# Five element products of a recurrent step, formed on GpSimd a step behind the scans

**Trace summary.** The page is one execution under the profiler, slowest core; times in us unless marked ns, Lnnn a source line. Parts: engine busy times, 40 slices in busy tenths (PEclk is TensorE's granted clock), DMA queues, the critical chain, the costliest instruction groups (busy, mean ns, idle before and its releaser), DMA issues.

```text
span 2265.3 us, 32795 instructions; the slowest of 8 cores (2248.6 to 2265.3 us)
## 1 busy us (share of the span) xinstructions
PE 1742.3 (77%) x10292; PEld 873.8 (39%) x10488; DVE 1138.3 (50%) x1722; ACT 919.1 (41%) x1671; POOL 406.0 (18%) x428
## 2 busy tenths in 40 slices
PE   4574657546777768898999995777675799898998
PEld 2232322213444444343444442444444344343443
DVE  6987868624666664323223212566667234343423
ACT  6777775634556662202021101565665221212120
POOL 2111101114232211010100004332220102020211
PEclk9786877668999998899999997899998899999999
DMA  9301111283444265420111044244436903021111
GB/s 187 68 19 65 57 47 47 82 199 69 109 94 105 69 138 126 86 84 29 66 46 42 34 103 100 57 104 103 99 76 131 188 8 103 28 91 41 61 33 56
DMA packets 82075, 183.98 MB, mean 81 GB/s; under 512 B 6130, under 2 KB 27122, under 8 KB 81908
## 3 DMA queue, kind: packets, MB, share of 16 engines
q0 software_dynamic: 38080, 59.87, 17.5%
q1 hardware_dynamic: 43828, 122.01, 15.9%
HBM read 195.58 MB, written 46.15 MB: 107 GB/s over the span
## 4 chain that ended last, share of the span: by engine, by line
PE 57%; DVE 15%; ACT 10%; issue 9%; DMA 6%; SPq 1%; POOL 1%; DVEq 1%; ACTq 0%; POOLq 0%
PE by_l L751 13%; PE bg_l L721 12%; PE ba_l L721 12%; PE psa_l L483 7%; DVE MX_l L1017 3%; DMA YL_l<-yb 3%; PE psa_l L535 2%; PE psa_l L557 2%; PE pr L389 2%; DVE SS_l L1003 2%; ACT PTB_l L1408 2%; PE psa_l L614 2%; PE psa_l L490 2%; PE po L404 1%; DVE BS L765 1%
## 5 line engine op out<-in xcount | busy, mean ns | idle before, releaser
L721 PE MATMUL bg_l<-HB_l,W1G_l 128*128 128x512 bf16 x1378 | 339.7, 387 | 51.6 <-DVE HACT_l L1153 49.8
L1153 DVE SCALAR_TENSOR_TENSOR HACT_l<-ba_l,SMW,GE_l 128x512 bf16<-128x512 f32 x176 | 132.1, 751 | 446.9 <-PE ba_l L721 384.3
L721 PE MATMUL ba_l<-HB_l,W1G_l 128*128 128x512 bf16 x1382 | 333.1, 381 | 1.4
L1481 ACT ACTIVATE GE_l<-bg_l,SMW 128x512 bf16<-128x512 f32 x176 | 121.0, 687 | 522.6 <-PE bg_l L721 520.7
L751 PE MATMUL by_l<-W2P_l,HACT_l 128*128 128x512 bf16 x1376 | 305.3, 379 | 1.7
L721 PEld LDWEIGHTS bg_l<-HB_l,W1G_l 128*128 128x128 bf16 x1408 | 139.0, 99 | 226.1 <-issue 68.7
L1396 ACT ACTIVATE PRB_l<-psa_l,MX_l 128x640 bf16<-128x640 f32 (+4 forms) x256 | 184.4, 724 | 70.8 <-DVE MX_l L1017 63.2
L1017 DVE TENSOR_REDUCE MX_l<-psa_l 128x2 f32<-128x1280 f32 (+4 forms) x128 | 169.3, 1322 | 77.2 <-PE psa_l L540 54.3
L721 PEld LDWEIGHTS ba_l<-HB_l,W1G_l 128*128 128x128 bf16 x1408 | 138.7, 99 | 169.5 <-issue 6.0
L751 PEld LDWEIGHTS by_l<-W2P_l,HACT_l 128*128 128x128 bf16 x1408 | 137.3, 98 | 163.3
L483 PE MATMUL psa_l<-WQKV_l,HQ_l 128*128 128x512 bf16 x720 | 190.7, 415 | 11.3 <-DVE HQ_l L963 4.9
(11 more groups left out here) (148 smaller groups left out, 2441.3 us busy)
## 6 DMA issues: line engine op xcount, KB each, us to landing
W1G_l<-w1i POOLq DMA_DIRECT2D x10, 2048.0 KB, 16.5
YR_l<-ya SPq DMA_DIRECT2D x32, 512.0 KB, 3.6
yb<-YR_l SPq DMA_DIRECT2D x32, 512.0 KB, 3.5
YL_l<-yb SPq DMA_DIRECT2D x64, 256.0 KB, 4.9
YS_l<-yb SPq DMA_DIRECT2D x32, 512.0 KB, 3.4
W2P_l<-w2p POOLq DMA_DIRECT2D x10, 1024.0 KB, 33.4
XB<-x SPq DMA_DIRECT2D x16, 512.0 KB, 4.4
ya<-Z SPq DMA_DIRECT2D x16, 512.0 KB, 2.8
```

Of the source, the lines that this page charges most:

```text
L721: i = pe.matmul(bank[:], R.W1G[j // 4][:, kc, s_ % 8 * 128: s_ % 8 * 128 + 128], R.HB[:, kc, :], start=(kc == 0), stop=(kc == CH - 1))
L1153: v.scalar_tensor_tensor(R.HACT[:, j, :], R.BA[jp][:], smw(f"b1i{l}")[:, 2 * j:2 * j + 1], R.GE[:, jp, :], ALU.add, ALU.mult).then_inc(dve ...
L1481: s.activation(R.GE[:, jp, :], R.BG[jp][:], AF.Gelu, bias=smw(f"b1i{l}")[:, 2 * j + 1:2 * j + 2]).then_inc(act_done.sem, act_done.tick("ge ...
```

**Starting point.**

| what | value |
|---|---|
| time, median of 3 runs | 2266.02 us (2265.45 to 2282.13) |
| profiled execution | 2266.85 us, span of its slowest core 2265.3 us |
| spans of the 8 cores | 2248.6 to 2265.3 us |
| busy over the span | PE 1742.3 us, DVE 1138.3, ACT 919.1, POOL 406.0 |

**Computes.**

```python
xk = x * time_mix_k + x_prev * (1.0 - time_mix_k)      # xv, xr likewise
k = jnp.einsum('bth,oh->bto', xk, W_k)
v = jnp.einsum('bth,oh->bto', xv, W_v)
r = _sigmoid(jnp.einsum('bth,oh->bto', xr, W_r))

def step(carry, kv):
    aa, bb, pp = carry
    k_t, v_t = kv
    ww = u + k_t
    p = jnp.maximum(pp, ww)
    e1 = jnp.exp(pp - p)
    e2 = jnp.exp(ww - p)
    wkv_t = (e1 * aa + e2 * v_t) / (e1 * bb + e2 + 1e-09)
    ww2 = w + pp
    p2 = jnp.maximum(ww2, k_t)
    e1b = jnp.exp(ww2 - p2)
    e2b = jnp.exp(k_t - p2)
    return ((e1b * aa + e2b * v_t, e1b * bb + e2b, p2), wkv_t)

out = jnp.einsum('bth,oh->bto', r * wkv, W_o)
x = x + _layernorm(out)
```

**Modification.** The five products move from VectorE to GpSimd, into a buffer OG of their own, in steps 0 to 14; step 15 keeps them on VectorE. GpSimd forms `AA - v` behind the scan AA and the carry copies of its step (`result1_g`), and the other four in the next step, ahead of that step's `n2`, `nz`, `n1` (`result2_g`, `result3_g`). Waits that named VectorE's products now name GpSimd's; the AA scan also waits for the copy `bo` and for `AA - v` of the step before. The carry copies are placed anew. To make room for OG, the scratch tile ZJ goes and the square in `y0_s` is written to X1T, with the wait for X1T's store moved ahead of it.

```diff
         AA = fsb("AA", [128, 2, FT + 2], BF16)
         UN = fsb("UN", [128, 2, FT], BF16)
+        OG = fsb("OG", [128, 2, FT], BF16)
         QD = fsb("QD", [128, 2, FT], F32)
...
         MV2 = fsb("MV2", [128, 2, 4], F32)
         MV3 = fsb("MV3", [128, 2, 4], F32)
-        ZJ = fsb("ZJ", [128, D], BF16)
         PK = front.enter_context(nc.psum_tensor("pk", [128, 2048], F32))
...
             return xa_in[t % 2], 16 * (t // 2 if t < 4 else t // 2 - 1)
 
+        def out_at(e, nm, ps):
+            d = dve_done if ps == NPS - 1 else pool_done
+            e.wait_ge(d.sem, d.at(nm, ps))
+
         def kpair(ps, j):
...
         def out_pe(pe, g):
             bb, tc = g // 4, g % 4
-            pe.wait_ge(dve_done.sem, dve_done.at("wk", 4 * bb + 3))
+            out_at(pe, "wk", 4 * bb + 3)
             if g == 0:
...
             v.wait_ge(act_done.sem, act_done.at("e2", ps))
             if ps:
-                v.wait_ge(pool_done.sem, pool_done.at("bo", ps - 1))
-                v.wait_ge(dve_done.sem, dve_done.at("nm", ps - 1))
+                v.wait_ge(pool_done.sem, pool_done.at("bq", ps - 1))
+                v.wait_ge(dve_done.sem, dve_done.at("qd", ps - 1))
             for j in range(2):
...
             v.wait_ge(act_done.sem, act_done.at("vt", ps, 1))
             if ps:
-                v.wait_ge(dve_done.sem, dve_done.at("wk", ps - 1))
+                v.wait_ge(dve_done.sem, dve_done.at("aa", ps - 1, 1))
             v.tensor_tensor(UN[:], E2[:], VT[:, k], ALU.mult
...
                                    ).then_inc(dve_done.sem, dve_done.tick("qd", ps))
             v.wait_ge(dve_done.sem, dve_done.at("un", ps))
+            if ps:
+                v.wait_ge(pool_done.sem, pool_done.at("bo", ps - 1))
+                v.wait_ge(pool_done.sem, pool_done.at("av", ps - 1))
             for j in range(2):
...
                                      CAA[:, oc:oc + 1], ALU.mult, ALU.add
                                      ).then_inc(dve_done.sem, dve_done.tick("aa", ps, j))
+
+        def result_v(v, ps):
+            p, k = ps % 4, ps % 2
             v.wait_ge(pool_done.sem, pool_done.at("ai", ps))
...
                 if 0 <= g < NT:
                     ln2_v(v, g)
-                if 1 <= ps <= NPS:
+                if ps == NPS:
                     wkv_v(v, ps - 1)
...
                 if ps < NPS:
                     state_v(v, ps)
+                if ps == NPS - 1:
+                    result_v(v, ps)
                 if last:
...
             k = ps % 2
             if ps >= 2:
-                s.wait_ge(dve_done.sem, dve_done.at("nm", ps - 2))
+                s.wait_ge(pool_done.sem, pool_done.at("nm", ps - 2))
             for j in range(2):
...
                              ).then_inc(act_done.sem, act_done.tick("vt", ps, j))
             if ps >= 2:
-                s.wait_ge(dve_done.sem, dve_done.at("wk", ps - 2))
+                s.wait_ge(pool_done.sem, pool_done.at("wk", ps - 2))
             for j in range(2):
...
         def sg_s(s, ps):
             p, k = ps % 4, ps % 2
+            if ps >= 2:
+                s.wait_ge(pool_done.sem, pool_done.at("sv", ps - 2))
             s.wait_ge(dve_done.sem, dve_done.at("dd", ps))
...
             s.wait_ge(act_done.sem, act_done.at("lq", ps))
             if ps:
-                s.wait_ge(dve_done.sem, dve_done.at("nq", ps - 1))
+                s.wait_ge(pool_done.sem, pool_done.at("nq", ps - 1))
             s.activation(RQ[:], QD[:], AF.Exp, scale=-1.0
...
             if g:
                 s.wait_ge(act_done.sem, act_done.at("sz", g - 1))
-            s.activation(ZJ[:], Z[:, g % 2, :], AF.Square, bias=MV3[:, g % 2, 0:1],
+            if g >= 2:
+                s.wait_ge(x1_out[g % 2], 16 * (g // 2))
+            s.activation(X1T[:, g % 2, :], Z[:, g % 2, :], AF.Square, bias=MV3[:, g % 2, 0:1],
                          accum_out=MV3[:, g % 2, 1:2]
...
             s.activation(MV3[:, g % 2, 2:3], MV3[:, g % 2, 2:3], AF.Exp, scale=-0.5
                          ).then_inc(act_done.sem, act_done.tick("r3", g))
-            if g >= 2:
-                s.wait_ge(x1_out[g % 2], 16 * (g // 2))
             s.activation(X1T[:, g % 2, :], Z[:, g % 2, :], AF.Identity,
...
 
         def carry_g(g, ps):
-            p = ps % 4
-            cs = slice(2 * p, 2 * p + 2)
+            cs = slice(2 * (ps % 4), 2 * (ps % 4) + 2)
             if ps:
...
             g.tensor_copy(PP[:, :, 0:1], CPP[:, cs].unsqueeze(2)
                           ).then_inc(pool_done.sem, pool_done.tick("pi", ps))
+            if ps:
+                g.wait_ge(dve_done.sem, dve_done.at("qd", ps - 1))
+            g.tensor_copy(BB[:, :, 1:2], CBB[:, cs].unsqueeze(2)
+                          ).then_inc(pool_done.sem, pool_done.tick("bi", ps))
+
+        def carry1_g(g, ps):
+            cs = slice(2 * (ps % 4), 2 * (ps % 4) + 2)
+            if ps:
+                g.wait_ge(pool_done.sem, pool_done.at("av", ps - 1))
+            g.tensor_copy(AA[:, :, 1:2], CAA[:, cs].unsqueeze(2)
+                          ).then_inc(pool_done.sem, pool_done.tick("ai", ps))
             g.wait_ge(dve_done.sem, dve_done.at("pp", ps, 1))
-            g.wait_ge(pool_done.sem, pool_done.at("pi", ps))
+            g.wait_ge(pool_done.sem, pool_done.at("ai", ps))
             g.tensor_copy(CPP[:, cs].unsqueeze(2), PP[:, :, FT:FT + 1]
                           ).then_inc(pool_done.sem, pool_done.tick("po", ps))
-            if ps:
-                g.wait_ge(dve_done.sem, dve_done.at("nm", ps - 1))
-            g.tensor_copy(BB[:, :, 1:2], CBB[:, cs].unsqueeze(2)
-                          ).then_inc(pool_done.sem, pool_done.tick("bi", ps))
-            g.tensor_copy(AA[:, :, 1:2], CAA[:, cs].unsqueeze(2)
-                          ).then_inc(pool_done.sem, pool_done.tick("ai", ps))
 
...
             cs = slice(2 * (ps % 4), 2 * (ps % 4) + 2)
             g.wait_ge(dve_done.sem, dve_done.at("bb", ps, 1))
-            g.wait_ge(pool_done.sem, pool_done.at("ai", ps))
+            g.wait_ge(pool_done.sem, pool_done.n)
             g.tensor_copy(CBB[:, cs].unsqueeze(2), BB[:, :, FT + 1:FT + 2]
...
             g.tensor_copy(CAA[:, cs].unsqueeze(2), AA[:, :, FT + 1:FT + 2]
                           ).then_inc(pool_done.sem, pool_done.tick("bo", ps))
+
+        def result1_g(g, ps):
+            k = ps % 2
+            g.wait_ge(pool_done.sem, pool_done.n)
+            g.wait_ge(dve_done.sem, dve_done.at("aa", ps, 1))
+            g.wait_ge(act_done.sem, act_done.at("vt", ps, 1))
+            g.tensor_tensor(OG[:], AA[:, :, 1:FT + 1], VT[:, k], ALU.subtract
+                            ).then_inc(pool_done.sem, pool_done.tick("av", ps))
+
+        def result2_g(g, ps):
+            k = ps % 2
+            g.wait_ge(pool_done.sem, pool_done.n)
+            g.wait_ge(act_done.sem, act_done.at("sg", ps, 1))
+            g.tensor_tensor(OG[:], OG[:], SG[:, k], ALU.mult
+                            ).then_inc(pool_done.sem, pool_done.tick("sv", ps))
+            g.wait_ge(pool_done.sem, pool_done.at("sv", ps))
+            g.tensor_tensor(OG[:], OG[:], VT[:, k], ALU.add
+                            ).then_inc(pool_done.sem, pool_done.tick("nm", ps))
+
+        def result3_g(g, ps):
+            b, p, k = ps // 4, ps % 4, ps % 2
+            g.wait_ge(act_done.sem, act_done.at("rq", ps))
+            g.wait_ge(pool_done.sem, pool_done.n)
+            g.tensor_tensor(OG[:], OG[:], RQ[:], ALU.mult
+                            ).then_inc(pool_done.sem, pool_done.tick("nq", ps))
+            g.wait_ge(pool_done.sem, pool_done.at("nq", ps))
+            g.wait_ge(act_done.sem, act_done.at("rg", ps, 1))
+            if b >= 2:
+                g.wait_ge(pe_done.sem, pe_done.at("o", 4 * (b - 2) + 3, 1))
+            g.tensor_tensor(WKVR[:, b % 2, 2 * p:2 * p + 2, :], OG[:], RG[:, k], ALU.mult
+                            ).then_inc(pool_done.sem, pool_done.tick("wk", ps))
 
...
             for ps in range(NPS + 6):
                 q = ps - 6
+                if ps == 0:
+                    carry_g(g, 0)
                 if ps < NPS:
-                    carry_g(g, ps)
+                    carry1_g(g, ps)
+                if 1 <= ps < NPS:
+                    result2_g(g, ps - 1)
+                    result3_g(g, ps - 1)
+                if ps < NPS:
+                    g.wait_ge(pool_done.sem, pool_done.n)
                 if 0 <= q < NT:
...
                 if ps < NPS:
                     carry2_g(g, ps)
+                    if ps + 1 < NPS:
+                        carry_g(g, ps + 1)
+                        result1_g(g, ps)
                 elif ps == NPS:
                     g.wait_ge(pe_done.sem, pe_done.at("r", NPS - 1, 1))
                     g.wait_ge(dve_done.sem, dve_done.at("mix", 2, NF - 1))
```

**Outcome.** Slower: a run takes 2.1% more time than it did.

The changed kernel took 2319.51 us (2315.76 to 2323.08) against 2266.02 us, each the median of three runs; the ratio of the means is 1.0212, 95% interval 1.0139 to 1.0286, so it is slower by about 50 us. All times here go by runs in which no die ran at a lower clock than the other; half of the changed kernel's runs are left out for that.

The account below looks back on a forecast made before the run. VectorE was taken to bound the earlier recurrent steps, ScalarE's scaling the mixing steps and a loop through TensorE the last six. 2266 us, less 10 gained on VectorE's path, plus 2 given back, made 2258 us, range 2238 to 2285.

Parts of the forecast that it names:

- what is given back: Recurrent steps: four GpSimd products end just ahead of the tiny norm operations ScalarE waits for; 1 or 2 us lost.
- strongest way to the other side: Recurrent steps: GpSimd and VectorE operations hold each other up, 2 to 3 us a step, 2300 us; slower by over 1% 0.16.
- a one-element norm operation of GpSimd: Sign in the profile before: it took 1.78 us beside the BB scan, so GpSimd's long operations might stretch likewise.
- The term for the gain: VectorE loses 3.9 us x 15 = 58 us of busy time; about 10 us on the path, in the first nine steps.
- the last six steps: End of the recurrent steps: TensorE's loop binds, none of the five products lies in it, so no gain there.
- Size of a product: On GpSimd: 1.9 us each from the nearest row, 128x1024 to bf16; about 9.5 us in a step of 20 to 24 us.
- the forecast's reading: Recurrent steps: VectorE sets the pace around 160 us, ScalarE's scaling binds in the mixing steps, TensorE's loop in the last six.

Follow-up runs that it names:

- e1b, e2b: Not a run but a name in the kernel's code: the operations E and DP give the exponents of it and its pair.

**Why the prediction was wrong.**

The prediction was 2258 us, with a range of 2238 to 2285: 10 us gained on VectorE's path, 2 us given back because GpSimd's small norm operations would come late. The kernel took 2319.51 us.

**The main cause.** While GpSimd ran its products, VectorE's four tensor-scalar operations E and DP (the exponents of `e1b` and `e2b`, formed behind the PP scan from DD, the difference of PP and k) could not run. They took 1.93 us each instead of 0.48, 5.8 us a step, 87 us over 15 steps, and the last step began 42 us later. With the same products on GpSimd but E and DP read from PSUM instead of SBUF, they took 0.75 us each, the last step began 43 us earlier than in the change, and the kernel took 2270.96 us. That the products alone do it, without the moved waits and carry copies, was shown the other way round: five such products added to the kernel before, for nothing, made it 90 us slower (2354.69 us, one run).

**The step that failed: what is given back.** The forecast gave back 1 or 2 us for late norm operations and kept the hold out of the sum. Against the changed kernel with its products cut to 8 of 512 columns (2265.59 us), which has all the moved waits and no hold, the full products cost 54 us. The forecast named the right engines in its strongest way to the other side, 2300 us if GpSimd and VectorE hold each other up, but looked for it at VectorE's bf16 scans and in the late norm operations. The scans were not hit: BB kept 1.271 us and AA 1.267, since none of them began while a product ran. The operations beside the products were E and DP, and the step in the argument that was left out was to lay the new GpSimd work, four operations behind the PP scan, over what VectorE does in the 9 us behind that scan. The trace of before already had a sign of it: a one-element norm operation of GpSimd that takes 0.27 us alone took up to 1.8 us beside a BB scan. The forecast read that as GpSimd's loss first, and gave a loss of more than 1% a chance of 16%.

**Not the norm operations.** ScalarE waited 12.1 us for GpSimd's norm term in the change and 13.6 us before. It did wait 36.8 us instead of 6.2 for VectorE's statistics, because those stand behind DP in VectorE's queue. Its copy of v now ends some waits together with a carry copy of GpSimd (16.2 us), but TensorE's product of v ended within 0.2 us of that each time, and the kernel with 8 columns has the same waits (15.1 us) and is not slow.

**The term for the gain.** The forecast took 58 us of VectorE's time off (52 us of work, 75 products of 0.69 us, and the gaps between them) and counted 10 us of it on the path, all in the first nine steps. With the products cut to 8 of 512 columns, so that VectorE is free of them and GpSimd nearly so, the last step began 8 us earlier, so the size was about right inside the block; but 4 us of it came in the last six steps, where the forecast had none, so the size is in part luck. The kernel's time did not show it: 2265.59 us, ratio 1.0014 (1.0003 to 1.0025). VectorE spent the freed time waiting for ScalarE's E ahead of the BB scan, 31.2 us instead of 11.4. Why the remaining 8 us do not reach the slowest core is not settled; the part of the program behind the block took some 4 us more in the profile with 8 columns, and it differs by some 10 us among the kernels profiled. Where VectorE had more to do, the move was worth more: with E and DP read from PSUM in both kernels, it took the time from 2291.07 to 2270.96 us.

**Size of a product.** 2.0 to 2.2 us instead of the 1.9 us taken from the nearest row, 10.6 instead of 9.5 us a step: a small miss that changed nothing.

**Why 87 us of hold cost about 50.** Against the kernel with 8 columns, where nothing is held, products of 256 columns held VectorE for 36 us and moved the last step by 10 us; the full ones held it for 87 us and moved it by 50. The waits for ScalarE's E ahead of BB take up much of the first part (31.2 us without a hold, 14.0 with 256 columns, 9.3 in the change). The place in the block counts too: of the 42 us by which the change's last step is late, 27 were lost in steps 4 to 9 and 13 in steps 10 to 15 under the same hold, which fits the forecast's reading that VectorE sets the pace in the earlier steps more than in the later ones.

**Which operations are held.** Of what runs beside a product, the statistics were never stretched (0.70 us from PSUM, 0.69 us from SBUF, also when the products were moved onto them); E and DP from SBUF, and the BB scan and DX with their two inputs from SBUF, were stretched where they began while a product ran, and kept their length where they were already running when it began (E 0.49 us, BB 1.28, DX 1.23). The Trainium skill, "GPSIMD Engine Reference", section 1 (Specifications), says that GpSimd's SBUF interfaces are shared with VectorE, with contention for VectorE instructions in a 2-port mode or with two SBUF inputs; "Advanced Engine Details and Errata", section VectorE Performance Modes, says that a 2-port mode needs source and destination in SBUF. The traces agree: from SBUF E takes 0.484 us and is held, from PSUM it takes 0.747 us and is not.

**What to carry to other kernels.**

Before work moves to GpSimd, list what VectorE runs at that very time: an f32 tensor-scalar from SBUF or an operation with two SBUF inputs will wait for the rest of the GpSimd instruction that runs, here 1.45 us on average for each product of 2.1 us. If such operations lie on the path, two things helped here: giving them a PSUM operand (from 2319.51 to 2270.96 us) and beginning the products behind DP, beside statistics (2289.49 us). Shorter products held less, but were measured with half of the work left out (2274.98 us); the same work in more and shorter instructions was not tried. None of the three came below the kernel before (2264.55 us). And time taken off an engine counts only until its next wait: 58 us freed on VectorE moved the last step by about 8 us.

**What the runs showed of the hardware.**

Products and held operations alternate instruction by instruction: one product, one tensor-scalar operation, one product, so that four short operations wait for four long ones, and a turn costs VectorE 2.3 us (4.66 us for two) where the operation alone takes 0.5 us. GpSimd lost next to nothing there: its products began 2.26 us apart beside the held E and DP (186.06, 188.32, 190.58 us) and also beside E and DP from PSUM (172.31, 174.57 us). The hold works in both directions, and what begins first keeps its length. GpSimd's one-element norm operations took up to 1.8 us beside a BB scan in the kernel before. Where five products were added to that kernel, the fifth began while VectorE's second bf16 product ran: that one kept its 0.69 us, and the product on GpSimd took 2.35 us instead of 1.89; VectorE's third began while that product ran and took 2.19 us. A tensor-scalar operation of 128x512 f32 takes 0.48 us from SBUF and 0.75 us from PSUM, so that the form that is not held by the products costs 0.26 us more.
